# Expert blocks of 512 and 256 rows in place of 512 alone, with the weight splits moved between the activation and its rounding

## The chip, the cores and the metric

The kernel runs on one core of a Trainium2 chip. The metric is the device time of one execution in microseconds (us). The engines are named as the profile names them: PE (TensorE, matrix products), PEld (its weight loads), DVE (VectorE), ACT (ScalarE), POOL (GpSimd) and SP (SyncE, which here only issues DMAs).

## What is computed

The input is 64 clips, each padded and cut into 64 patches of 256 values, so 4096 tokens. Cut to what matters, the reference is:

```python
h = tokenise(x)                                   # patches @ W + b, layer norm
h = h + attention(layernorm(h))                   # 16 heads, hyperbolic distance, softmax(-distance)
xf = layernorm(h)                                 # [4096, 256]
probs = softmax(xf @ router_w + router_b)         # 4 experts
top_p, top_i = top_k(probs, 2); top_p /= top_p.sum()
h_e = silu(xf @ w1[e]) * (xf @ w3[e])             # 256 -> 1024, each of 4 experts
out = h + sum_e gate[:, e] * (h_e @ w2[e])        # 1024 -> 256
```

Each token goes to its two best experts, so the expert part has 8192 real rows. How many of them fall to each expert is known only at run time.

## The kernel before

**Two phases.** `attention_phase` walks over 16 pairs of 128-token tiles. For each pair it writes the attention result to `out` and scatters every normalised token row twice into `rows`, a DRAM buffer with one region for each expert. Behind the rows of each region SP writes padding rows (`write_padding`), whose token number points at a dump area behind the output. `mixture_phase` then runs the experts block by block. Each phase is one block of engine programs, and the second begins when all engines have left the first.

**The table.** When the counts are known, DVE works out, in a chain of small instructions each of which waits for the one before (`link`), which expert and which first row each block has. It casts the result to integers (L790). SP reads the table to address its loads of rows and weights. POOL's last scatter of `rows` (L1002) waits for the padding (`pad_out`).

**A block.** There are `BLOCKS` = (8192 + 4 * 511) // 512 = 19 blocks of 512 rows, enough for any split among the experts. A block's weights are loaded anew: eight chunks `wa` of 256 KB and eight chunks `wb` of 128 KB. All products are made in three single-pass terms: each operand is split into a high part (ACT rounds it, `high`, L1177: `wah`, `wbh`, `xh`, `hh`) and the rest (DVE subtracts, `low`, L1180: `wal`, `wbl`, `xl`, `hl`). For each of the eight chunks `c` of 128 hidden units:

- PE makes `hidden(i, c)`, twelve matmuls at L1140 with 512 moving columns, six into the bank of the first product and six into that of the second. Then it makes `output(i, c - 2)` (LAG is 2), twelve matmuls at L1156 with 256 moving columns, three for each 128-row tile. After chunk 5 it transposes the rows of the next block, eight matmuls at L1126.
- ACT applies Silu to the first product (`act1`, L1217), waits for DVE's `hid`, rounds it to `hh`, then rounds a chunk of the next block's `wa` and a chunk of `wb`. After `hh` of chunk 6 it also rounds the next block's `xh`, and at chunk 1 it scales half of the previous block's output rows (`rows_out`, `oy`, L1209).
- DVE multiplies to get `hid` (L1276), waits for `hh`, makes `hl`, then `wal` and `wbl`, with `xl` and its half of `oy` (L1267) at the same places.
- POOL works out the gates, and adds the finished `oy` to `out` by indirect DMA, one for each 128-row tile (L1322). It waits for the adds of one block before it goes on.
- SP loads the weights of the block after next, each as its buffer comes free (waits at L87), and that block's rows `xg` behind chunk 6.

The order on each engine is the order of the program, and the engines meet only through semaphores. A first-product bank can be written again when the Silu two chunks back is done, a second-product bank when the `hid` two chunks back is done. The loops run over two blocks a turn.

Of the kernel before, what the change touches and what calls it, by code (L numbers as in the profile page):

```python
# [35 lines left out]
BLOCKS = (2 * TOKENS + EXPERTS * (BLOCK - 1)) // BLOCK  # L36
# [8 lines left out]
for _name, _width in (("ident", 128), ("onerow", 128), ("tri", 128), ("ones", 128), ("row_q", 1), ("row_y", 1),  # L45
                      ("after", 16), ("before", 16), ("region", 4), ("steps", 9), ("number", 2),
                      ("blockno", BLOCKS), ("eps_tok", 1), ("eps_ln", 1), ("one", 1), ("dump", 4)):
    C[_name] = (_at, _at + _width)
    _at += _width
# [3 lines left out]
def constants():  # L53
# [20 lines left out]
    put("steps", np.arange(9) * BLOCK)  # L74
    put("number", p[:, None] + np.arange(2) * 128)
    put("blockno", np.arange(BLOCKS))
# [44 lines left out]

class Shared:
# [17 lines left out]
    def load_rows(self, sp, rows, i, par):  # L140
        r = sp.value_load(self.table[0:1, bass.ds(i + BLOCKS, 1)], min_val=0, max_val=EXPERTS * REGION)  # L141
        sp.dma_start(self.xg[par][:, :, :], rows[bass.ds(r, BLOCK), :].rearrange("(s p) n -> p s n", p=128))\  # L142
          .then_inc(self.x_in[par], 16)

    def expert(self, sp, i):
        return sp.value_load(self.table[0:1, bass.ds(i, 1)], min_val=0, max_val=EXPERTS - 1)
# [8 lines left out]
def attention_phase(nc, patches, w_tok, vecs, w_qkv, w_o, w_r, consts, w13, w2, out, rows, shared):  # L155
    with ExitStack() as ctx:
# [80 lines left out]
        cmpb = sb("cmpb", [128, 4, 9])  # L237
        nb = sb("nb", [128, 4])
        cum = sb("cum", [128, 4])
        past = sb("past", [128, 4, BLOCKS])  # L240
        be = sb("be", [128, BLOCKS])
        bs = sb("bs", [128, 3, BLOCKS])
        brow = sb("brow", [128, BLOCKS])
        bt1 = sb("bt1", [128, BLOCKS])
        bt2 = sb("bt2", [128, BLOCKS])
# [32 lines left out]
        def _(sp):  # L278
# [9 lines left out]
            def write_padding():  # L288

                sp.wait_ge(S["pad_ready"], 1)  # L290
                sp.wait_ge(S["padrow_ready"], 1)
                for e in range(EXPERTS):
                    end = sp.value_load(padrow[0:1, e:e + 1], min_val=e * REGION, max_val=e * REGION + TOKENS - 2 * TILE)
                    for at, tiles in ((0, 4), (BLOCK, 2)):
                        sp.dma_start(rows[bass.ds(end + at, tiles * 128), :].rearrange("(s p) n -> p s n", p=128),
                                     pad[:, 0:tiles, :]).then_inc(S["pad_out"], 16)

                sp.dma_start(rows[EXPERTS * REGION:EXPERTS * REGION + BLOCK, :].rearrange("(s p) n -> p s n", p=128),
                             pad[:, :, :]).then_inc(S["pad_out"], 16)
# [23 lines left out]
            e = shared.expert(sp, 0)  # L323
# [186 lines left out]
        def _(dve):  # L510
# [249 lines left out]
            def link(ins):  # L760
# [4 lines left out]
            dve.wait_ge(S["slot_step"], SLOTTED * (PAIRS - 1) + BASED)  # L765
            link(dve.tensor_tensor(cnt[:, :], base[:, :], k("region"), ALU.subtract))
# [3 lines left out]
            link(dve.tensor_copy(cum[:, 0:1], nb[:, 0:1]))  # L770
            for e in range(1, 4):
                link(dve.tensor_tensor(cum[:, e:e + 1], cum[:, e - 1:e], nb[:, e:e + 1], ALU.add))
            link(dve.tensor_tensor(past[:, :, :], k("blockno").unsqueeze(1).to_broadcast([128, 4, BLOCKS]),
                                   cum[:, :].unsqueeze(2).to_broadcast([128, 4, BLOCKS]), ALU.is_ge))
            link(dve.tensor_tensor(be[:, :], past[:, 0, :], past[:, 1, :], ALU.add))
            link(dve.tensor_tensor(be[:, :], be[:, :], past[:, 2, :], ALU.add))
            link(dve.tensor_tensor(bs[:, :, :], past[:, 0:3, :], nb[:, 0:3].unsqueeze(2).to_broadcast([128, 3, BLOCKS]),
                                   ALU.mult))
            link(dve.tensor_tensor(bt1[:, :], k("blockno"), bs[:, 0, :], ALU.subtract))
            link(dve.tensor_tensor(bt1[:, :], bt1[:, :], bs[:, 1, :], ALU.subtract))  # L780
            link(dve.tensor_tensor(bt1[:, :], bt1[:, :], bs[:, 2, :], ALU.subtract))
            link(dve.tensor_scalar(bt1[:, :], bt1[:, :], float(BLOCK), None, ALU.mult))
            link(dve.tensor_scalar(bt2[:, :], be[:, :], float(REGION), None, ALU.mult))
            link(dve.tensor_tensor(brow[:, :], bt1[:, :], bt2[:, :], ALU.add))

            link(dve.tensor_scalar(bt1[:, :], brow[:, :], -1.0, float(EXPERTS * REGION), ALU.mult, ALU.add))
            link(dve.tensor_tensor(bt2[:, :], bt1[:, :], past[:, 3, :], ALU.mult))
            link(dve.tensor_tensor(tabf[:, BLOCKS:2 * BLOCKS], brow[:, :], bt2[:, :], ALU.add))
            link(dve.tensor_copy(tabf[:, 0:BLOCKS], be[:, :]))
            dve.tensor_copy(shared.table[:, :], tabf[0:1, :]).then_inc(S["tab_ready"], 1)  # L790
# [3 lines left out]
            link(dve.tensor_copy(chosen[:, :, 3], past[:, 2, :]))  # L794

# [157 lines left out]
        def _(pool):  # L953
# [7 lines left out]
            def step(i, par):  # L961
# [35 lines left out]
                if isinstance(c, int) and c == PAIRS - 1:  # L997
                    pool.wait_ge(S["pad_out"], 16 * (2 * EXPERTS + 1))
# [8 lines left out]
def mixture_phase(nc, rows, w13, w2, consts, out, shared):  # L1007


    with ExitStack() as ctx:  # L1010
# [32 lines left out]
        LAST = BLOCKS - 1  # L1043
# [5 lines left out]
        def walk_blocks(eng, body):  # L1049
            body(0, 0, 0, True, False)  # L1050
            body(1, 1, 0, False, False)
            with eng.Fori(0, (LAST - 2) // 2) as n:
                for s in range(2):
                    body(2 * n + 2 + s, s, n + 1, False, False)
            body(LAST, LAST % 2, LAST // 2, False, True)

        @block.sync
        def _(sp):
# [4 lines left out]
            shared.load_rows(sp, rows, 0, 0)  # L1063
            e = shared.expert(sp, 0)
# [5 lines left out]
            def load_x(i, par):  # L1070

                wait(sp, S["t_done"], i - 1)
                wait(sp, S["tok_ready"], i - 1)
                wait(sp, S["gsel_ready"], i - 1)
                shared.load_rows(sp, rows, i, par)
# [12 lines left out]
            def expert(i):  # L1088
                return shared.expert(sp, i)

            load_x(1, 1)
            e = expert(1)
# [5 lines left out]
            def body(j, par, e1, e2):  # L1098
                for c in range(FCH):
                    if e2 is not None:  # L1100
                        load_wa(j + 2, e2, c)
                    if AHEAD + c < FCH:
                        load_wb(j + 1, e1, AHEAD + c)
                    elif e2 is not None:
                        load_wb(j + 2, e2, AHEAD + c - FCH)
                    if c == 6 and e2 is not None:
                        load_x(j + 2, par)
            body(0, 0, expert(1), expert(2))
            with sp.Fori(0, (LAST - 2) // 2) as n:
                for s in range(2):  # L1110
                    j = 2 * n + 1 + s
                    body(j, (1 + s) % 2, expert(j + 1), expert(j + 2))
            body(LAST - 1, (LAST - 1) % 2, expert(LAST), None)

        @block.tensor
        def _(pe):
            pe.wait_ge(S["ident_in"], 16)

            def transpose_x(i, par, loads):

                pe.wait_ge(x_in[par], 16 * loads)
                wait(pe, S["xh_ready"], KC * i)
                wait(pe, S["xl_ready"], KC * i)
# [265 lines left out]
```

## Time and profile before

| | before |
|---|---|
| time, median of 3 runs | 1175.57 us (1174.53 to 1176.5) |
| the profiled execution | 1177.8 us, its span 1176.0 us |
| PE, PEld busy | 1076.8 us (92%), 876.9 us (75%) |
| DVE, ACT, POOL busy | 749.3, 684.2, 299.4 us |
| chain that ended last | PE L1140 36%, PE L1156 19%, PE L1126 2% |
| DMA | 107.79 MB, mean 92 GB/s |

The profile is one execution with the start and the duration of each instruction. A row that ends in brackets also says how long the engine had been idle and who released it. Durations of matmuls overlap, since they are pipelined, so the pace of PE is read from the distance between starts. The distance between the starts of neighbours on ACT and DVE is likewise shorter than the duration printed for one.

### The profile page before, as it was taken

The numbers are of one execution on the slowest core, as the hardware profiler recorded it, in microseconds if no ns is written. First come the engines' busy times: TensorE is split into PE (matmuls) and PEld (weight loads), VectorE is DVE, ScalarE is ACT, GpSimd is POOL, SyncE is SP. The second block draws the span as 40 slices with busy tenths as digits, with TensorE's granted clock in tenths as the row PEclk, the third lists the DMA queues.
The fourth block names the chain that finished last, engine by engine and source line by source line (L and its number), as shares of the span: only waits on it lengthen the run. The fifth ranks groups of instructions, "written<-read, shape, count | busy, mean of one in ns | idle before, by whom it ended". The sixth has DMA issues, their size and how long they took to land.

```text
span 1176.0 us, 27997 instructions
## 1 busy us (share of the span) xinstructions
PE 1076.8 (92%) x9304; PEld 876.9 (75%) x9304; DVE 749.3 (64%) x1647; ACT 684.2 (58%) x1174; POOL 299.4 (25%) x481
## 2 busy tenths in 40 slices
PE   5899999999999986189999999999999999999994
PEld 3566666666666654168888888888888888888884
DVE  2588888887888875366555566555556655555641
ACT  3677777777777875255545545554555555455541
POOL 0023333232333433202122222212222221222222
PEclk8899999999999986589999999999999999999997
DMA  2001111111111111584354455445445543544311
GB/s 86 28 29 47 54 58 45 63 45 45 45 47 53 38 48 47 176 275 122 114 131 118 120 130 130 119 113 132 115 122 130 130 120 111 129 117 122 76 18 18
DMA packets 81714, 107.79 MB, mean 92 GB/s; under 512 B 8704, under 2 KB 55424, under 8 KB 81664
## 3 DMA queue, kind: packets, MB, share of 16 engines
q1 hardware_dynamic: 67648, 88.51, 24.7%
q0 software_dynamic: 14016, 18.62, 8.5%
q8 instruction: 30, 0.49, 0.2%
q14 instruction: 20, 0.16, 0.0%
HBM read 76.31 MB, written 26.59 MB: 88 GB/s over the span
## 4 chain that ended last, share of the span: by engine, by line
PE 56%; POOL 1%; DMA 0%; issue 0%; DVE 0%; SPq 0%; ACT 0%; DVEq 0%; POOLq 0%
PE PB L1140 36%; PE PB L1156 19%; PE PB L1126 2%; POOL result L1322 1%; DMA xg<-rows 0%; DVE xl L1180 0%; ACT xh L1177 0%; DVE oy L1267 0%; SPq L141 0%; DVEq L1010 0%; SPq L1059 0%; SPq L142 0%; POOLq L93 0%; POOLq L87 0%; SPq L1062 0%
## 5 line engine op out<-in xcount | busy, mean ns | idle before, releaser
L1322 POOL DMA_INDIRECT result<-oy,tok x76 | 133.6, 1758 | 443.9 <-DVE oy L1267 403.9
L1140 PE MATMUL PB<-xh,wah 128*128 128x512 f32 x608 | 240.7, 396 | 2.1 <-DVE xl L1180 2.1
L1140 PE MATMUL PB<-xl,wah 128*128 128x512 f32 x608 | 239.0, 393 | 0.0
L1140 PE MATMUL PB<-xh,wal 128*128 128x512 f32 x608 | 237.3, 390 | 0.0
L1177 ACT ACTIVATE hh<-hid 128x512 fp32r<-128x512 f32 x152 | 96.0, 632 | 224.7 <-DVE hid L1276 224.7
L1276 DVE TENSOR_TENSOR hid<-PB,act 128x512 f32<-128x512 f32 x152 | 105.2, 692 | 150.8 <-ACT act L1217 118.7
L1180 DVE TENSOR_TENSOR hl<-hid,hh 128x512 fp32r<-128x512 f32 x152 | 105.3, 693 | 111.3 <-ACT hh L1177 111.3
L1156 PE MATMUL PB<-wbh,hl 128*128 128x256 f32 x608 | 172.1, 283 | 0.0
L1156 PE MATMUL PB<-wbl,hh 128*128 128x256 f32 x608 | 172.0, 283 | 0.0
L1156 PE MATMUL PB<-wbh,hh 128*128 128x256 f32 x608 | 171.2, 282 | 0.0
L1217 ACT ACTIVATE act<-PB 128x512 f32<-128x512 f32 x152 | 90.9, 598 | 82.5 <-PE PB L1140 82.5
L1140 PEld LDWEIGHTS PB<-xh,wal 128*128 128x128 f32 x608 | 114.6, 189 | 25.0
L1140 PEld LDWEIGHTS PB<-xh,wah 128*128 128x128 f32 x608 | 115.3, 190 | 22.4 <-ACT wah L1177 2.5
L1140 PEld LDWEIGHTS PB<-xl,wah 128*128 128x128 f32 x608 | 115.2, 189 | 18.4
L1156 PEld LDWEIGHTS PB<-wbl,hh 128*128 128x128 f32 x608 | 116.1, 191 | 5.8
L1156 PEld LDWEIGHTS PB<-wbh,hh 128*128 128x128 f32 x608 | 116.1, 191 | 5.8
L1156 PEld LDWEIGHTS PB<-wbh,hl 128*128 128x128 f32 x608 | 116.1, 191 | 0.0
L1180 DVE TENSOR_TENSOR wal<-wa,wah 128x512 fp32r<-128x512 f32 x152 | 103.8, 684 | 14.1 <-ACT wah L1177 14.0
L474 PE MATMUL PS<-K 128*128 128x512 f32 x192 | 100.8, 651 | 0.0
L1177 ACT ACTIVATE wah<-wa 128x512 fp32r<-128x512 f32 x152 | 94.1, 620 | 2.4 <-DMA wa<-in_w 2.4
L972 POOL TENSOR_TENSOR t<-mask 128x2 f32<-128x2 f32 x16 | 3.1, 196 | 284.6 <-DVE mask L688 284.6
L400 PE MATMUL PS<-tq,tk 32*64 32x128 f32 x2048 | 45.3, 310 | 21.9 <-ACT tk L846 19.4
(150 smaller groups left out, 1785.7 us busy)
## 6 DMA issues: line engine op xcount, KB each, us to landing
wa<-in_w SPq DMA_DIRECT2D x152, 256.0 KB, 2.8
wb<-in_w SPq DMA_DIRECT2D x152, 128.0 KB, 2.5
xg<-rows SPq DMA_DIRECT2D x19, 528.0 KB, 3.8
pt<-in_patches SPq DMA_DIRECT2D x16, 256.0 KB, 2.6
held<-h SPq DMA_DIRECT2D x16, 256.0 KB, 2.3
result<-x SPq DMA_DIRECT2D x16, 256.0 KB, 2.2
rows<-pad SPq DMA_DIRECT2D x5, 528.0 KB, 3.4
result<-oy,tok POOLq DMA_INDIRECT x76, 4.4
```

The lines of the kernel that those rows point to most:

```text
L400: mm = pe.matmul(PS[64 * c:64 * c + 64, D + r, m * 128:(m + 1) * 128], tk[row, u, m, 64 * c:64 * c + 64], tq[row, u, 2 * m + c, :, :].rear ...
L474: pe.matmul(PS[:, bank, :], k("ident"), K[:, 0:512], start=True, stop=True)
L972: link(1, pool.tensor_tensor(t2[:, :, 0:1], mask[p.par][:, :, 0:1], mask[p.par][:, :, 1:2], ALU.add))
L1126: mm = pe.transpose(PS[:, T + c, r * 128:(r + 1) * 128], xg[par][:, r, c * 128:(c + 1) * 128], ident[:, :])
L1140: mm = pe.matmul(PS[:, bank + c % 2, :], a[:, c, w, m, :], b[:, m, :], start=(m == 0 and t == 0), stop=(m == KC - 1 and t == 2))
L1156: mm = pe.matmul(PS[:, O + r // 2, (r % 2) * DM:(r % 2 + 1) * DM], a[:, c % 4, r * 128:(r + 1) * 128], b[:, c, :], start=(c == 0 and t == ...
L1177: act.activation(dst, src, ACT.Copy).then_inc(S[ready], 1)
L1180: dve.tensor_tensor(dst, src, hi.bitcast(F32), ALU.subtract).then_inc(S[ready], 1)
L1217: act.activation(act1[:, c % 2, :], PS[:, H1 + c % 2, :], ACT.Silu).then_inc(S["act1_ready"], 1)
L1276: dve.tensor_tensor(hid[:, c % 2, :], PS[:, H3 + c % 2, :], act1[:, c % 2, :], ALU.mult)\
L1322: pool.indirect_dma_start(out[:, :], bass.IndirectOffsetOnAxis(ap=tok[par][:, t, :], axis=0), oy[:, t, :], None, compute_op=ALU.add).then_ ...
```

## The change

The 8192 rows are now covered by `WHOLES` = 13 blocks of 512 rows and `HALVES` = 9 blocks of 256 rows. An expert gives its full 512s to whole blocks until all thirteen are used, and the rest goes to half blocks. Blocks 0 to 4 are whole, then half and whole ones alternate from block 5 (half) to block 21 (half, the last). A half block has 256 moving columns in `hidden`, two row tiles in `output`, four transposes, and one `oy` on each of ACT and DVE. Its weights are the same. The table is computed in a longer chain. The padding is four DMAs of 512 rows and one of 256, in place of four of 512, four of 256 and one of 512. On ACT and DVE the split of the next block's `wa` chunk moves from behind `hh`/`hl` to between Silu (or `hid`) and `hh` (or `hl`).

```diff
-BLOCKS = (2 * TOKENS + EXPERTS * (BLOCK - 1)) // BLOCK
+HALF = BLOCK // 2
+WHOLES = -(-(2 * TOKENS - EXPERTS * (BLOCK - 1)) // BLOCK)
+HALVES = (2 * TOKENS - WHOLES * BLOCK + EXPERTS * (HALF - 1)) // HALF
+BLOCKS = WHOLES + HALVES
...
+        half = i >= 5 and i % 2 == 1
+        self.tiles = 2 if half else 4
+        self.width = 128 * self.tiles
+        self.per = self.tiles // 2
...
-                    for at, tiles in ((0, 4), (BLOCK, 2)):
-                        sp.dma_start(rows[bass.ds(end + at, tiles * 128), :].rearrange("(s p) n -> p s n", p=128),
-                                     pad[:, 0:tiles, :]).then_inc(S["pad_out"], 16)
+                    sp.dma_start(rows[bass.ds(end, 2 * HALF), :].rearrange("(s p) n -> p s n", p=128),
+                                 pad[:, :, :]).then_inc(S["pad_out"], 16)
...
+            for i in range(5):
+                body(Part(i - 1) if i else None, Part(i), Part(i + 1))
+            with eng.Fori(0, HALVES - 1) as n:
+                body(Part(4, n), Part(5, n), Part(6, n))
+                body(Part(5, n), Part(6, n), Part(7, n))
+            body(Part(BLOCKS - 2), LAST, None)
...
-                            mm = pe.matmul(PS[:, bank + c % 2, :], a[:, c, w, m, :], b[:, m, :],
+                            mm = pe.matmul(PS[:, bank + c % 2, 0:b.width], a[:, c, w, m, :], x[b.par][:, m, 0:b.width],
...
-                for r in range(4):
-                    for t, (a, b) in enumerate(((hh, wbh), (hh, wbl), (hl, wbh))):
+                for r in range(b.tiles):
+                    col = r % b.per
+                    for t, (a, w) in enumerate(((hh, wbh), (hh, wbl), (hl, wbh))):
...
-                    act.activation(act1[:, c % 2, :], PS[:, H1 + c % 2, :], ACT.Silu).then_inc(S["act1_ready"], 1)
+                    act.activation(act1[:, c % 2, 0:b.width], PS[:, H1 + c % 2, 0:b.width], ACT.Silu)\
+                       .then_inc(S["act1_ready"], 1)
+                    if not b.last:
+                        split_a(after.i, c)
                     act.wait_ge(S["hid_ready"], n + 1)
                     wait(act, S["o_done"], n - 3)
-                    high(act, hid[:, c % 2, :], hh[:, c % 4, :], "hh_ready")
...
-                    if not last:
-                        split_a(i + 1, c)
```

DVE's part of the body has the same move. The table, cut to the lines that differ in kind:

```diff
-            link(dve.tensor_tensor(cmpb[:, :, :], cnt[:, :].unsqueeze(2).to_broadcast([128, 4, 9]),
-                                   k("steps").unsqueeze(1).to_broadcast([128, 4, 9]), ALU.is_gt))
-            link(dve.tensor_reduce(nb[:, :], cmpb[:, :, :], AX.X, ALU.add))
+            link(dve.tensor_tensor(cmpw[:, :, :], cnt[:, :].unsqueeze(2).to_broadcast([128, 4, 8]),
+                                   k("steps").unsqueeze(1).to_broadcast([128, 4, 8]), ALU.is_ge))
+            link(dve.tensor_reduce(wholes[:, :], cmpw[:, :, :], AX.X, ALU.add))
...
+            link(dve.tensor_scalar(cumw[:, :], cumw[:, :], float(WHOLES), None, ALU.min))
...
+            link(dve.tensor_tensor(cmph[:, :, :], rest[:, :].unsqueeze(2).to_broadcast([128, 4, 6]),
+                                   k("halfsteps").unsqueeze(1).to_broadcast([128, 4, 6]), ALU.is_gt))
+            link(dve.tensor_reduce(halves[:, :], cmph[:, :, :], AX.X, ALU.add))
...
             link(dve.tensor_copy(chosen[:, :, 3], past[:, 2, :]))
...
+            link(dve.tensor_reduce(brow[:, :], bt2[:, :, :], AX.X, ALU.add))
...
+            dve.tensor_copy(shared.table[:, :], tabf[0:1, :]).then_inc(S["tab_ready"], 1)
```

Before, 21 linked instructions stand ahead of the cast into `table` and the four that make `chosen` behind it. After, 44 stand ahead of it, `chosen` among them.

## Rows read from the trace of the kernel before

**Rows 1.** Page, parts 1 and 2: busy times, PE's slices and its granted clock

```profile
PE 1076.8 (92%) x9304; PEld 876.9 (75%) x9304; DVE 749.3 (64%) x1647; ACT 684.2 (58%) x1174; POOL 299.4 (25%) x481
PE   5899999999999986189999999999999999999994
PEclk8899999999999986589999999999999999999997
```

**Rows 2.** Busy time by stretch: stretch, length, PE PEld DVE ACT POOL, PEclk, DMA

```profile
440.00:460.00 20.00, 10.73 (x213) 8.34 (x206) 13.63 (x36) 13.55 (x19) 5.01 (x13) 0.75 0.14 49
509.00:511.00 2.00, 2.00 (x6) 1.57 (x5) 1.22 (x2) 1.18 (x3) 0.00 (x0) 0.50 1.04 377
800.00:840.00 40.00, 40.00 (x236) 35.50 (x235) 23.55 (x41) 20.18 (x41) 8.96 (x13) 1.00 0.49 124
```

**Rows 3.** Chain that ended last, in order of time: start, length, what

```profile
605.40 2.75 PE PB L1140 x12
...
674.03 2.75 PE PB L1140 x12
...
1156.29 4.32 PE PB L1156 x36
```

**Rows 4.** PE in order of time: start, duration, line, operands, form

```profile
508.07 0.63 PE L1140 MATMUL PB<-xl,wah 128*128 128x512 f32 x1
...
511.06 0.56 PE L1140 MATMUL PB<-xh,wal 128*128 128x512 f32 x1
...
801.89 0.40 PE L1140 MATMUL PB<-xh,wah 128*128 128x512 f32 x1
...
804.64 0.28 PE L1156 MATMUL PB<-wbh,hh 128*128 128x256 f32 x1
...
805.95 0.29 PE L1156 MATMUL PB<-wbh,hl 128*128 128x256 f32 x1
```

**Rows 5.** DVE, then ACT, in order of time, around chunk 6

```profile
811.94 1.28 DVE L1180 TENSOR_TENSOR xl<-PB,xh 128x512 fp32r<-128x512 f32 x2
813.14 0.68 DVE L1180 TENSOR_TENSOR wal<-wa,wah 128x512 fp32r<-128x512 f32 x1
813.74 0.42 DVE L1180 TENSOR_TENSOR wbl<-wb,wbh 128x256 fp32r<-128x256 f32 x1
814.12 0.69 DVE L1276 TENSOR_TENSOR hid<-PB,act 128x512 f32<-128x512 f32 x1
...
812.16 0.63 ACT L1177 ACTIVATE wah<-wa 128x512 fp32r<-128x512 f32 x1
812.68 0.42 ACT L1177 ACTIVATE wbh<-wb 128x256 fp32r<-128x256 f32 x1
812.99 0.60 ACT L1217 ACTIVATE act<-PB 128x512 f32<-128x512 f32 x1
```

**Rows 6.** The end of the attention phase, in order of time

```profile
464.12 1.05 POOL L1002 DMA_INDIRECT rows<-xrow,ihi  x1 [0.86 <-POOL ilo L995]
...
482.67 0.19 DVE L766 TENSOR_TENSOR cnt<-base,K 128x4 f32<-128x4 f32 x1 [1.40 <-POOL base L978]
...
487.27 0.17 DVE L790 CAST table<-tabf 1x38 int32<-1x38 f32 x1
...
488.01 1.04 POOL L1002 DMA_INDIRECT rows<-xrow,ihi  x1 [2.71 <-DMA rows<-pad]
...
488.17 0.91 SPq L149 DMA_DIRECT2D wa<-in_w  x2
...
491.88 0.96 POOL L1002 DMA_INDIRECT rows<-xrow,ilo  x1 [0.30 <-issue]
498.38 0.34 SPq L1059 DMA_DIRECT2D identb<-in_consts  x1
```

**Rows 7.** POOL in order of time: the adds of one block, and what follows

```profile
929.25 1.61 POOL L1322 DMA_INDIRECT result<-oy,tok  x1 [21.80 <-DVE oy L1267]
...
940.74 0.30 POOL L1306 CAST tok<-xg 128x4 uint32<-128x4 f32 x1 [3.43 <-DMA result<-oy,tok]
```

**Rows 8.** The end of the kernel, in order of time

```profile
1160.32 0.28 PE L1156 MATMUL PB<-wbh,hl 128*128 128x256 f32 x1
...
1160.64 0.88 DVE L1267 TENSOR_SCALAR oy<-PB,gate 128x256 f32<-128x256 f32 x2 [2.17 <-PE PB L1156]
1162.41 1.56 POOL L1322 DMA_INDIRECT result<-oy,tok  x1 [20.23 <-DVE oy L1267]
...
1167.99 1.55 POOL L1322 DMA_INDIRECT result<-oy,tok  x1 [0.30 <-issue]
```

More of the change, by code:

```diff
@@ L779, in _ @@
[L779 to L784, printed above, removed]
@@ L1096, in _, with body @@
                 load_wb(1, e, c)
-            def body(j, par, e1, e2):
+            def body(b1, b2):
+                e1 = shared.expert(sp, b1)
+                e2 = None if b2 is None else shared.expert(sp, b2)
                 for c in range(FCH):
-                    if e2 is not None:
-                        load_wa(j + 2, e2, c)
+                    if b2 is not None:
+                        load_wa(b2.i, e2, c)
                     if AHEAD + c < FCH:
[L1103 to L1113, printed above, removed]
+                        load_wb(b1.i, e1, AHEAD + c)
+                    elif b2 is not None:
+                        load_wb(b2.i, e2, AHEAD + c - FCH)
+                    if c == 6 and b2 is not None:
+                        load_x(b2)
+            for i in range(3):
+                body(Part(i + 1), Part(i + 2))
+            with sp.Fori(0, HALVES - 1) as n:
+                body(Part(4, n), Part(5, n))
+                body(Part(5, n), Part(6, n))
+            body(Part(BLOCKS - 2), LAST)
+            body(LAST, None)
         @block.tensor
@@ L1210, in rows_out, with body @@
+            def rows_out(b):
+                act.wait_ge(S["o_done"], FCH * (b.i + 1))
+                act.wait_ge(S["gate_ready"], b.i + 1)
+                wait(act, S["added"], 32 * b.pairs)
+                for r in range(b.per):
+                    act.activation(oy[:, r, :], PS[:, O, r * DM:(r + 1) * DM], ACT.Copy, scale=gate[b.par][:, r:r + 1])\
                        .then_inc(S["oy_act"], 1)
-            def body(i, par, half, first, last):
+            def body(before, b, after):
@@ L1227, in body @@
+                    if c == LAG - 1 and not b.first:
+                        rows_out(before)
+                    if c == 6 and not b.last:
+                        split_x(after)
                     if AHEAD + c < FCH:
-                        split_b(i, AHEAD + c)
-                    elif not last:
-                        split_b(i + 1, AHEAD + c - FCH)
+                        split_b(b.i, AHEAD + c)
+                    elif not b.last:
+                        split_b(after.i, AHEAD + c - FCH)
@@ L1334, in program @@
+            gates(Part(0))
+            for i in range(1, 5):
+                gates(Part(i))
+                scatter(Part(i - 1))
+            with pool.Fori(0, HALVES - 1) as n:
+                gates(Part(5, n))
+                scatter(Part(4, n))
+                gates(Part(6, n))
+                scatter(Part(5, n))
+            gates(LAST)
+            scatter(Part(BLOCKS - 2))
+            scatter(LAST)
 def program(nc, patches, w_tok, vecs, w_qkv, w_o, w_r, w13, w2, consts, out):
```

292 lines of the change are left out of this document (153 added, 139 removed).

## The prediction, made before the changed kernel ran

> **What bounds the kernel now.** I read the page first: PE is busy for 92% of the span, DVE for 64%, ACT for 58% [rows 1]. PE's slices show two phases with a hole between them, and in the second phase every slice is full at the full granted clock. So the expert phase, from about 507 us to the end, is one unbroken run of PE. The stretch from 800 to 840 us says the same in numbers: PE busy for 40.00 of 40.00 us at clock 1.00, DVE for 23.55, ACT for 20.18, the DMA engines for 0.49 [rows 2]. The chain that ended last repeats one piece of twelve matmuls; the same piece is met again 674.03 - 605.40 = 68.63 us later, and no wait lies between the two [rows 3]. The reader is to see that this is two blocks, 34.31 us each, and that only fewer or shorter PE instructions can shorten it, until DVE or ACT come to stand in the way.
>
> **The price of a matmul.** Durations overlap, so I take distances between starts. Twelve 512-column matmuls lie between 801.89 and 804.64, which is 0.229 us each. Between 804.64 and 805.95 lie eleven steps of the 256-column kind, 0.119 us each [rows 4]. A chunk is 12 x 0.229 + 12 x 0.119 = 4.18 us, eight of them 33.44, and the eight transposes take the remaining 0.87. Both kinds have the same 128 x 128 stationary operand and the same data type, so a `hidden` matmul cut to 256 columns has the form of an `output` matmul, and I price it at 0.119.
>
> **Term 1, the blocks on PE.** A half block has 96 + 48 = 144 matmuls at 0.119, 17.16 us, and four transposes, 0.44: 17.6 us. That is 51% of a whole block for half the rows. Six whole blocks go, nine half ones come: 6 x 34.31 = 205.9 against 9 x 17.6 = 158.4, a gain of **47.5 us**. In rows of work this is 9728 against 8960.
>
> **Term 2, the weight splits and the half blocks.** The work on the weights is per block, not per row, so here the cover shrinks. Distances on DVE are 0.60 for 512 elements and 0.38 for 256; on ACT 0.52 and 0.31 [rows 5]. A half chunk costs DVE `hid` 0.38, `wal` 0.60, `hl` 0.38, `wbl` 0.38 = 1.74 us, and ACT 1.45, under PE's 18 x 0.119 = 2.14. In a half block DVE adds two `xl` of a whole block (1.20) and two `oy` (0.88): 16.0 us against 17.6 of PE, or 19.0 with the two whole `output` steps that its body inherits. DVE is thus at 84% there. Its throughput suffices; the order decides. With the new order ACT rounds `wah` while DVE multiplies, and DVE subtracts `wal` while ACT rounds `hh`. The moved `wah` waits for the second product, behind which `hh` had to wait anyway. In whole blocks this is worth nothing on PE, since the waits that it fills were covered.
>
> At one place the cover is gone: chunk 6 of a half block, where `xh` and `xl` of the following whole block are made. Time 0 is the end of its second product. DVE runs `hid` at 0; `wah` ends at 0.63, `wal` starts then, `hl` at about 1.23 (`hh` ended at 0.94, no wait), the two `xl` at 1.61 and 2.21; the last ends at 2.9. PE's last matmul of that product started at -0.28, and it still has 6 + 12 + 6 matmuls ahead of the next block: -0.28 + 25 x 0.119 = 2.7 us. With three or four handoffs of 0.04 us, as from the end of PE's last matmul (1160.32 + 0.28) to DVE's start at 1160.64 [rows 8], the stall is **0.35 us**, eight times, **2.8 us**. The bounds are 0, if PE's side is a little longer, and 8 x 1.0 = 8 us, if one more 512-element subtraction falls ahead of it. I take the hand-worked value. In a whole block PE has 5.4 us of work there and DVE is done after 3.1.
>
> **Other queues in a half block.** POOL: from the first add of a whole block to the next operation are 940.74 - 929.25 = 11.5 us [rows 7]. A half block's body begins with four groups of twelve 256-column steps (5.7 us) before the last row sums of the whole block ahead of it are there, and 1.8 us later its adds start [rows 8]: they end at 19.0. The half block's own `oy` is written at 168 x 0.119 = 20.0 in the last block and at some 26 in the others. Cost 0, at most 1 at the end. SP: a half block needs the same 16 weight loads, which SP issues 0.91 - 0.34 = 0.57 us apart [rows 6], 9.1 us of 17.6, so a few microseconds of table reads still fit. DMA: 3.15 MB of weights and up to 0.54 MB of rows in 17.6 us are some 210 GB/s, where the trace shows 377 GB/s in one stretch [rows 2]. Each load is asked for a whole block ahead. Cost 0.
>
> **Term 3, the end.** The last block is a half: one `oy` instead of two on each engine (0.44 us), and two adds fewer, each (1167.99 - 1162.41) / 3 = 1.86 us apart [rows 8]. Gain **4.2 us**.
>
> **Term 4, the seam of the phases.** Two things change and only the later one counts. The table: 21 links took 487.27 - 482.67 = 4.60 us, 0.219 each; 44 take 9.6, so the cast starts at 492.3, SP's two loads 0.9 later and end at 494.1. The padding: POOL's scatter waited 2.71 us for it where 0.86 is usual [rows 6]; with 2.4 MB instead of 3.7 MB it should be there in time, which brings POOL forward by up to 1.85. The second phase starts at 498.38, which is 5.5 us behind POOL's last scatter. If that distance is mainly the landing of POOL's data, POOL still decides and 1.85 us are gained. If it counts from the last engine whoever it is, SP's 494.1 puts the start at 499.6, a loss of 1.3. I take a gain of **0.5**, between the ends, and keep both.
>
> **The sum.** -47.5 + 2.8 - 4.2 - 0.5 = -49.4 us. The profiled execution took 1177.8 us (span 1176.0), so it would take 1128.4. The median of the runs is 2.2 us lower, 1175.57, which gives **1126.2 us**.
>
> **Rivals.**
>
> *A. DVE and ACT set the pace of the half blocks.* If handoffs and PSUM reads make a half chunk slower than its 2.14 us, DVE carries a delay into chunk 6, where it has no slack. For it: 84% load and a two-way dependence (`hid` to `hh` to `hl`, `wah` to `wal`). Against it: 0.4 us of slack in each ordinary chunk. One 512-element and two 256-element steps late per pair are 1.3 us more, 8 x 1.3 = 10: **1137 us**. Chance 0.18.
>
> *B. PE's clock falls at each stall.* The granted clock was 0.50 in the first microseconds of the phase, behind a long pause, and a mean of 0.75 over a stretch of the attention phase with many pauses [rows 2]. At 0.50 the 512-column matmuls stood (511.06 - 508.07) / 7 = 0.427 us apart [rows 4], and nine of them passed so. A relapse like it costs 9 x 0.198 = 1.8 us; at eight seams of a half and a whole block 14 us: **1141 us**. Against it: a stall of 0.35 us is far shorter than the pauses in those rows. Chance 0.07. The Trainium skill speaks for B: "TensorE: Matmul & The Clock Gate", section "Why this matters for your kernels", advises for products with fewer than 512 rows to pad them up or to reorder the loop, because the clock otherwise falls again between bursts. By that rule padded 512 blocks would be the better shape and the time would be B's; the trace has 256-column matmuls in every chunk at clock 1.00, but none of its stretches is made of them alone.
>
> *C. A narrower `hidden` matmul does not cost half.* This one ends slower than before. The place is the 96 `hidden` matmuls of a half block, 864 in all. Should each cost more than 0.119 + 49.4 / 864 = 0.176 us, the gain is gone, and at the full 0.229 it would be 1126 + 864 x 0.110 = **1221 us**. Against it is the 0.119 of the `output` matmuls. What could do it is the change of the bank or the waits ahead of each group, which have shown no gap so far. Chance 0.02.
>
> *D. No stall at all and the seam at its best*, 2.8 + 1.35 us less: **1122 us**. Chance 0.08, beside 0.65 for the forecast (1123 to 1132).
>
> **Range and chances.** From D to B: 1121 to 1142 us holds all but C and a few hundredths. A difference of 0.2% (2.4 us) is about what a measurement of this kernel can tell from no change. Faster 0.97, same 0.01, slower 0.02.
>
> **What would show it.** In the profile after: twelve `hidden` matmuls of a half block 1.43 us apart end to end, a pair of a whole and a half block every 52.2 us, PE's waits for `xl` eight times some 0.35 us and nothing else, clock 1.00 throughout, last PE instruction to the end 4 us nearer. A is right if DVE has no idle time in half blocks and PE waits over 1 us a pair; B if the granted clock leaves 1.00 behind block 5; C if `hidden` starts stand more than 0.12 apart. The prediction is wrong by more than its range if a wait of PE for weights, `act1` or `oy` appears that none of the terms has.

## The result, and the profile after

The changed kernel took **1131.25 us** (median of 4 runs, 1130.26 to 1131.64), the kernel before beside it 1176.03 us (1174.53 to 1178.32). The ratio is 0.9616, 95% interval 0.9599 to 0.9634: 44.8 us less. The forecast was 49.4 us less, 1126.2 us, with a range of 1121 to 1142.

First parts 1 and 2 of the changed kernel's page, with the lines that answer to [rows 1]:

```profile
span 1129.6 us, 29015 instructions
PE 1034.2 (92%) x9436; PEld 855.5 (76%) x9436; DVE 773.0 (68%) x1765; ACT 715.0 (63%) x1273; POOL 283.9 (25%) x487
PE   5899999999999997529999999999999999999996
PEclk8899999999999999559999999999999999999998
```

PE executes more matmuls in less time. DVE's and ACT's shares rise, since the splits of the weights are made for 22 blocks instead of 19. The granted clock is 1.00 in every stretch of 20 us from 520 to 1120 us, so the half blocks did not lower it. Busy time by stretch (columns as in [rows 2]), both from the alternating part:

```profile
700.00:740.00 40.00, 40.00 (x261) 36.61 (x260) 26.96 (x52) 24.73 (x52) 8.03 (x8) 1.00 0.51 133
800.00:840.00 40.00, 39.57 (x244) 35.41 (x243) 26.20 (x50) 23.39 (x48) 4.76 (x10) 1.00 0.50 132
```

The first holds no seam of a half and a whole block, the second one: there 0.43 us of PE are missing. PE's waits of the expert phase, summed by what it waited for, and then the same piece of the chain that ended last in two pairs on end, as in [rows 3]:

```profile
PE PB L1178 <- DMA xg<-rows: 20.4, 1, 20.4
PE PB L1192 <- DVE xl L1233: 5.7, 9, 2.1
```

```profile
720.25 2.77 PE PB L1192 x12
...
773.05 2.77 PE PB L1192 x12
```

A pair of a whole and a half block takes 773.05 - 720.25 = 52.8 us. Of the nine waits for `xl`, one (2.1 us) is at the start of the phase and was there before; the other eight, 3.6 us together, stand where a whole block follows a half one, the seams that the prediction spoke of. PE waits for nothing else in the blocks.

**Where the time went.** The spans of the two profiled executions differ by 1176.0 - 1129.6 = 46.4 us, in five pieces, each the distance between the same two events in [rows 4], [rows 6], [rows 8] and the rows below:

| piece | before | after | difference |
|---|---|---|---|
| start to `cnt` (untouched attention phase) | 482.67 | 481.57 | -1.1 |
| `cnt` to the first DMA of the expert phase | 15.71 | 13.87 | -1.8 |
| from there to PE's first `hidden` matmul | 9.13 | 9.08 | -0.1 |
| first `hidden` to last `output` matmul | 652.8 | 614.0 | -38.8 |
| last `output` matmul to the end | 15.7 | 11.1 | -4.6 |

The first piece I do not count as an effect of the change: the work ahead of `cnt` differs in the padding alone, and over the thirteen kernels profiled here `cnt` started anywhere between 479.75 and 482.67. The other pieces lie where the prediction looked for them.

The seam of the phases, in order of time:

```profile
481.57 0.20 DVE L791 TENSOR_TENSOR cnt<-base,K 128x4 f32<-128x4 f32 x1 [1.45 <-POOL base L1029]
...
485.05 1.04 POOL L1053 DMA_INDIRECT rows<-xrow,ihi  x1 [0.84 <-POOL ilo L1046]
...
488.92 0.96 POOL L1053 DMA_INDIRECT rows<-xrow,ilo  x1 [0.30 <-issue]
...
491.05 0.17 DVE L845 CAST table<-tabf 1x44 int32<-1x44 f32 x1
491.95 0.91 SPq L170 DMA_DIRECT2D wa<-in_w  x2
...
495.44 0.34 SPq L1111 DMA_DIRECT2D identb<-in_consts  x1
```

POOL no longer waits for the padding (0.84 us idle where it was 2.71), and its last scatter starts 7.35 us behind `cnt` instead of 9.21. The table is cast 9.48 us behind `cnt` instead of 4.60. The expert phase still begins 6.5 us behind the start of POOL's last scatter.

Chunk 6 of a half block, in order of time, and PE at the seam behind it:

```profile
744.73 0.38 ACT L1270 ACTIVATE act<-PB 128x256 f32<-128x256 f32 x1 [1.01 <-PE PB L1192]
...
745.13 0.28 PE L1192 MATMUL PB<-xh,wal 128*128 128x256 f32 x1
...
745.51 0.42 DVE L1330 TENSOR_TENSOR hid<-PB,act 128x256 f32<-128x256 f32 x1 [1.00 <-ACT act L1270]
745.59 0.63 ACT L1230 ACTIVATE wah<-wa 128x512 fp32r<-128x512 f32 x1 [0.48 <-PE PB L1192]
...
746.26 0.69 DVE L1233 TENSOR_TENSOR wal<-wa,wah 128x512 fp32r<-128x512 f32 x1 [0.33 <-ACT wah L1230]
...
746.87 0.42 DVE L1233 TENSOR_TENSOR hl<-hid,hh 128x256 fp32r<-128x256 f32 x1
...
747.20 1.28 DVE L1233 TENSOR_TENSOR xl<-PB,xh 128x512 fp32r<-128x512 f32 x2
...
748.01 0.28 PE L1209 MATMUL PB<-wbh,hl 128*128 128x256 f32 x1
...
748.72 0.49 PE L1192 MATMUL PB<-xh,wah 128*128 128x512 f32 x1 [0.43 <-DVE xl L1233]
```

The last matmul of the second product ended at 745.13 + 0.28 = 745.41. ACT and DVE had both idled for 1.0 us ahead of it, and then everything of the chunk stands in one chain: `wah`, `wal`, `hl`, `xl`, `xl`, and PE starts 3.3 us behind that end. It could have started at 748.13, one step behind its last `output` matmul.

### The profile page after: what moved, and what is told of

Read it like the earlier page. It is cut to its first block, busy times and chain, and to the rows that moved or that the text cites. A ratio compares the mean times of both kernels' runs of the same rounds, so it can differ in the third digit from the quotient of the medians.

```text
span 1129.6 us, 29015 instructions
## 1 busy us (share of the span) xinstructions
PE 1034.2 (92%) x9436; PEld 855.5 (76%) x9436; DVE 773.0 (68%) x1765; ACT 715.0 (63%) x1273; POOL 283.9 (25%) x487
## 4 chain that ended last, share of the span: by engine, by line
PE 52%; DVE 1%; issue 1%; ACT 1%; DMA 0%; POOL 0%; SPq 0%; DVEq 0%; ACTq 0%; POOLq 0%
PE PB L1192 34%; PE PB L1209 17%; PE PB L1178 1%; DVE xl L1233 1%; ACT wah L1230 0%; DMA xg<-rows 0%; POOL result L1378 0%; DVE hl L1233 0%; ACT xh L1230 0%; DVE oy L1321 0%; SPq L162 0%; DVEq L1313 0%; SPq L1111 0%; DVE wal L1233 0%; ACTq L91 0%
## 5 line engine op out<-in xcount | busy, mean ns | idle before, releaser
L1192 PE MATMUL PB<-xh,wah 128*128 128x512 f32 (+1 forms) x704 | 248.5, 353 | 5.7 <-DVE xl L1233 5.7
L1192 PE MATMUL PB<-xl,wah 128*128 128x512 f32 (+1 forms) x704 | 245.4, 349 | 0.0
L1192 PE MATMUL PB<-xh,wal 128*128 128x512 f32 (+1 forms) x704 | 244.5, 347 | 0.0
L1330 DVE TENSOR_TENSOR hid<-PB,act 128x512 f32<-128x512 f32 (+1 forms) x176 | 102.4, 582 | 180.3 <-ACT act L1270 141.2
L1270 ACT ACTIVATE act<-PB 128x512 f32<-128x512 f32 (+1 forms) x176 | 89.8, 510 | 108.5 <-PE PB L1192 105.3
L1192 PEld LDWEIGHTS PB<-xh,wal 128*128 128x128 f32 x704 | 133.9, 190 | 17.5
L1192 PEld LDWEIGHTS PB<-xl,wah 128*128 128x128 f32 x704 | 134.5, 191 | 12.8
L1230 ACT ACTIVATE hh<-hid 128x512 fp32r<-128x512 f32 (+1 forms) x176 | 95.3, 542 | 25.1 <-DVE hid L1330 16.4
L1233 DVE TENSOR_TENSOR hl<-hid,hh 128x512 fp32r<-128x512 f32 (+1 forms) x176 | 102.2, 581 | 10.7 <-ACT hh L1230 7.6
L1233 DVE TENSOR_TENSOR wbl<-wb,wbh 128x256 fp32r<-128x256 f32 x176 | 73.3, 418 | 2.4 <-ACT wbh L1230 2.4
```

The source lines that it names most:

```text
L1192: mm = pe.matmul(PS[:, bank + c % 2, 0:b.width], a[:, c, w, m, :], x[b.par][:, m, 0:b.width], start=(m == 0 and t == 0), stop=(m == KC - 1 ...
L1230: act.activation(dst, src, ACT.Copy).then_inc(S[ready], 1)
L1233: dve.tensor_tensor(dst, src, hi.bitcast(F32), ALU.subtract).then_inc(S[ready], 1)
L1270: act.activation(act1[:, c % 2, 0:b.width], PS[:, H1 + c % 2, 0:b.width], ACT.Silu)\
L1330: dve.tensor_tensor(hid[:, c % 2, 0:b.width], PS[:, H3 + c % 2, 0:b.width], act1[:, c % 2, 0:b.width], ALU.mult).then_inc(S["hid_ready"], 1)
```

## Experiments

The expectations speak of a theory and its rivals. Theory: PE's phase is longer than forecast mainly because of the chain at chunk 6, which takes longer than I had worked out. The rivals were that DVE has not the throughput for half blocks, that a half block costs PE more, and that the seam of the phases behaves otherwise.

**1. The splits behind again, blocks as in the change.**

```diff
-                    if not b.last:
-                        split_a(after.i, c)
                     act.wait_ge(S["hid_ready"], n + 1)
...
                     if c == 6 and not b.last:
                         split_x(after)
+                    if not b.last:
+                        split_a(after.i, c)
```

The same on DVE.

> The blocks of the change, but on ACT and DVE the split of wa stands behind hh and hl again, as in the kernel before. In the changed kernel a pair of a whole and a half block takes 52.82 us, of which PE stands still for about 0.7 us at the half-to-whole seam. Theory (a chain at chunk 6, fed by DVE's order): in the old order a half chunk costs DVE hid 0.42, the wait for hh, 0.46 to hl's start, then 0.38 + 0.60 + 0.38, together 2.24 us against 2.14 of PE, so DVE comes into chunk 6 late by some 0.7 to 1.5 us and the seam grows by about 1 us: 8 us in all, about 1139 us (1136 to 1142). Rival (the stall at the seam is only wal standing ahead of xl): with wal behind xl the seam shrinks by 0.6 us eight times: about 1126.5 us. Rival 2 (the order is worth nothing, as in whole blocks): 1131 us.

Measured: 1134.32 us, ratio 0.9635 (0.9611 to 0.9659), 3.1 us more than the changed kernel in the medians; PE's phase, from the first `hidden` to the last `output` matmul, is 4.0 us longer in the profile (618.0 against 614.0). The pair takes 53.34 us in the second round of the loop, 0.5 more than in the changed kernel, and PE waits 1.02 us for `xl` where it was 0.43. The sign is that of the theory, the size is 0.4 to 0.5 of the 8 us expected, and the time lies below the expected range. The rival with `wal` out of the way of `xl` is excluded as a whole, although that part of it acts: the chain loses the 0.61 us of `wal`, and since the wait still grew by 0.59, DVE's delay must put some 1.2 us on it.

**2. The order alone, on the 19 whole blocks.** The same move in the kernel before.

> The 19 blocks of 512 rows of the kernel before, with only the move of the wa split. Theory: in whole blocks PE has 5.4 us of work where DVE is done after 3.1, nothing waits, and the blocks stay 34.31 us apart: same as before, 1176 us within 0.2%. Rival (the order gives or costs something on PE of itself): another distance of the blocks, in either direction, over 0.1 us each, 2 us and more.

Measured: 1176.7 us, ratio 1.0002 (0.9991 to 1.0013). In whole blocks the order is worth nothing.

**3. The row splits first.**

```diff
                 for c in range(FCH):
                     n = FCH * b.i + c
+                    if c == 6 and not b.last:
+                        split_x(after)
...
-                    if c == 6 and not b.last:
-                        split_x(after)
```

On ACT and DVE.

> The changed kernel, with the splits of the next block's rows (xh on ACT, xl on DVE) moved from the end of chunk 6 to its beginning, ahead of Silu and hid. Theory (a chain at chunk 6): ACT waits 1.0 us and DVE 1.0 us there, the transposed rows are there already, so xl is ready over 1 us before PE asks for it; the eight stalls of about 0.7 us are gone and a pair takes 52.1 us: about 1125.5 us (1124.5 to 1127). Rival (DVE or ACT have not the throughput in half blocks): the delay comes out at another wait of PE, for act1, hid or hl, and the time stays at 1131 us. Rival 2 (a half block costs more on PE itself): the pair stays above 52.5 us without any wait of PE.

Measured: 1125.64 us, ratio 0.9551 (0.9518 to 0.9584), 5.6 us less than the changed kernel in the medians and 5.8 us in the spans. Only experiment 11, which adds to it, has a lower median. One of its four runs took 1120.57 us, 5 us less than the others, which is why its interval is wide. DVE and ACT around the start of chunk 6 of a half block, then PE at its end:

```profile
742.99 1.09 ACT L1230 ACTIVATE xh<-PB 128x512 fp32r<-128x512 f32 x2 [0.29 <-PE PB L1178]
...
743.63 1.29 DVE L1233 TENSOR_TENSOR xl<-PB,xh 128x512 fp32r<-128x512 f32 x2
...
744.83 0.41 DVE L1332 TENSOR_TENSOR hid<-PB,act 128x256 f32<-128x256 f32 x1
...
746.99 0.28 PE L1209 MATMUL PB<-wbh,hl 128*128 128x256 f32 x1
747.11 0.40 PE L1192 MATMUL PB<-xh,wah 128*128 128x512 f32 x1
```

`xl` is done at 744.92, 2.2 us before PE asks for it, in time in which both engines had idled. PE goes from 256 columns to 512 without a gap (0.12 us), and its only wait for `xl` is the one at the start of the phase. A pair takes 771.36 - 719.22 = 52.14 us:

```profile
719.22 2.77 PE PB L1192 x12
...
771.36 2.77 PE PB L1192 x12
```

So each seam cost 52.81 - 52.14 = 0.67 us. The rows give it as a delay of 748.72 - 748.13 = 0.59 and 0.10 more to the second matmul, which in a running stream stands 0.23 behind the first and here, at 749.05, 0.33.

**4. One more subtraction in the chain.**

```diff
                 wait(dve, S["h3_done"], FCH * (i - 1) + c + 1)
+                if c == 6:
+                    dve.tensor_tensor(spare[:, :], wa[:, c, :, :, :].rearrange("p b c d -> p (b c d)"),
+                                      wah[:, c, :, :, :].rearrange("p b c d -> p (b c d)").bitcast(F32),
+                                      ALU.subtract)
```

> The changed kernel with one more subtraction of 128x512 on DVE in chunk 6, ahead of wal, written to a buffer that nobody reads. Theory (a chain at chunk 6): it lies in the chain only where a whole block follows a half one, 8 x 0.61 = 4.9 us, and is hidden in the twelve whole blocks: about 1136.1 us, the seam at 1.3 us. Rival (throughput of DVE in half blocks with play between the engines): part of it is swallowed, 2 us or less. Rival 2 (DVE sets the pace everywhere): 21 x 0.61 = 12.8 us.

Measured: 1136.37 us, ratio 0.9658 (0.9634 to 0.9681), 5.1 us more than the changed kernel. PE behind the same seam:

```profile
749.05 0.49 PE L1193 MATMUL PB<-xh,wah 128*128 128x512 f32 x1 [1.04 <-DVE xl L1234]
```

A wait of 1.04 us where it was 0.43: the whole 0.61 comes through, in eight places, and none in whole blocks. The chain is the bound there, with no play. Eight times 0.61 are 4.9 us, and PE's phase is 4.9 us longer (618.8).

**5. A longer table.**

```diff
+            for _ in range(20):
+                link(dve.tensor_copy(tabf[:, 0:BLOCKS], be[:, :]))
             dve.tensor_copy(shared.table[:, :], tabf[0:1, :]).then_inc(S["tab_ready"], 1)
```

> The changed kernel with 20 more linked copies on DVE ahead of the cast of the table, 20 x 0.215 = 4.3 us. In the changed kernel SP's two weight loads end 11.29 us behind the start of cnt (481.57 to 492.86) and the second phase begins 13.87 us behind it; POOL's last scatter begins 6.51 us before that. Theory (the phase ends with its last engine, POOL at present, with 2.57 us or less between SP's end and the start): SP becomes the last, its loads end 15.6 us behind cnt, the second phase begins 15.7 to 18.2 us behind it, so 1.8 to 4.3 us later. Rival (a fixed 5.5 us behind the last engine whoever it is): 21.1 us behind cnt, 7.3 us later.

The seam in order of time:

```profile
480.45 0.19 DVE L791 TENSOR_TENSOR cnt<-base,K 128x4 f32<-128x4 f32 x1 [1.41 <-POOL base L1031]
...
487.79 0.96 POOL L1055 DMA_INDIRECT rows<-xrow,ilo  x1 [0.30 <-issue]
...
495.29 0.91 SPq L170 DMA_DIRECT2D wa<-in_w  x2
...
496.67 0.34 SPq L1113 DMA_DIRECT2D identb<-in_consts  x1
```

The phase begins 16.22 us behind `cnt`, 2.35 later than in the changed kernel, for a chain that is 4.45 longer. POOL's last scatter stands where it stood, 7.34 us behind `cnt`. The phase begins 0.47 us behind the end of SP's loads (495.29 + 0.91), so SP is now the last, and when it is, its price is half a microsecond. The single run took 1131.87 us, as the changed kernel did (1131.25): the reading is of the seam alone, and the later start is in part given back behind it, as the last section tells. The 5.5 us from the end of POOL's last scatter to the new phase belong to POOL, and are not what every last engine costs. The changed kernel had about 2.1 us to spare on the table's side.

**6. The padding as before**, nine DMAs and the wait for them, in the changed kernel.

> The changed kernel with the nine padding DMAs of the kernel before (3.7 MB) in place of five (2.4 MB). Theory (the gain at the seam of the phases is POOL's wait for the padding): POOL is idle for 2.7 us ahead of its last scatters again, and the distance from cnt to the second phase is 15.7 us as before instead of 13.87. Rival (the gain came from elsewhere, or varies from run to run): 13.9 us.

```profile
481.26 0.19 DVE L792 TENSOR_TENSOR cnt<-base,K 128x4 f32<-128x4 f32 x1 [1.41 <-POOL base L1030]
...
486.59 1.04 POOL L1054 DMA_INDIRECT rows<-xrow,ihi  x1 [2.71 <-DMA rows<-pad]
...
496.98 0.34 SPq L1112 DMA_DIRECT2D identb<-in_consts  x1
```

POOL idles 2.71 us again and the distance is 15.72 us, as in the kernel before. The gain at the seam is POOL's wait for the padding, all of it. The single run took 1132.23 us.

**7. PE's wait for the rows last.** In `hidden` the wait for `act1` moves ahead of those for `xh` and `xl`.

> The changed kernel, with PE's wait for act1 moved ahead of its waits for xh and xl at the start of hidden. In the changed kernel PE's first matmul behind the seam starts 0.24 us after the last xl ended, where other handoffs take 0.04. Theory (PE still has one more wait on a register's value to take behind the one that comes last): the distance falls by 0.05 to 0.15 us and the seam with it, about 1 us in all. Rival (it is the price of waking PE from any such wait): 0.24 us as it is.

At the corresponding seam `xl` ends at 746.52 and PE starts at 746.67:

```profile
745.24 1.28 DVE L1235 TENSOR_TENSOR xl<-PB,xh 128x512 fp32r<-128x512 f32 x2
...
746.67 0.47 PE L1194 MATMUL PB<-xh,wah 128*128 128x512 f32 x1 [0.34 <-DVE xl L1235]
```

That is 0.15 us where it was 0.24, and the wait is 0.34 instead of 0.43. So of the 0.2 us by which this handoff was longer than I took it to be, about half is one more wait that PE has to take behind the one that came last; the other half stays unexplained. Its single run took 1128.66 us; its span is 2.8 us shorter than that of the changed kernel, but 1.8 of them are an earlier `cnt`; the other 1.0 is what it gains, 0.12 a pair.

**8. Both edits together** (3 and 7).

> The two edits that shorten the seam together: the row splits ahead of Silu and hid in chunk 6, and PE's waits for the rows last. Theory: with the rows ready early nothing of the seam is left that the order of PE's waits could shorten, so it is the time of the rows-first kernel alone, 1125.6 us, within 0.2%, and a pair takes 52.13 us. Rival (the order of waits saves a little in every chunk, 176 of them): up to 0.1 us a chunk of a half block, 7 us less.

Measured: 1126.14 us, ratio 0.9569 (0.9556 to 0.9582), the same as experiment 3 within the error. The order of the waits pays only where PE waits.

**9. The row splits first, the weight splits behind.**

> Row splits first in chunk 6, but the split of wa behind hh and hl as in the kernel before. Theory (only the chain at chunk 6 ever reaches PE, and it is cut here): DVE's half chunk of 2.24 us is a little longer than PE's 2.16, the delay stays under the 1 us or more that xl now has, so the pair stays at 52.13 us and the time at 1125.6 us: the move of the wa split is then worth nothing. Rival (the move is what keeps DVE from falling behind): a stall for xl, act1 or hl of 0.3 us or more in each pair, 1128 us or more.

Measured: 1129.21 us, ratio 0.9591 (0.9576 to 0.9605), 3.6 us more than experiment 3. The theory as I had put it, that only the chain at chunk 6 ever reaches PE, falls here. PE has no stall at chunk 6 any more, but a new one in the following whole block, eight times: these blocks' first `output` matmul waits 0.26 us, and the pair takes 758.79 - 706.25 = 52.54 us, 0.4 more than in experiment 3. First the sum of PE's waits, then a half block's chunk on DVE:

```profile
PE PB L1209 <- DVE oy L1321: 2.1, 8, 0.3
```

```profile
737.50 0.42 DVE L1332 TENSOR_TENSOR hid<-PB,act 128x256 f32<-128x256 f32 x1
738.41 0.42 DVE L1233 TENSOR_TENSOR hl<-hid,hh 128x256 fp32r<-128x256 f32 x1 [0.48 <-ACT hh L1230]
738.93 0.69 DVE L1233 TENSOR_TENSOR wal<-wa,wah 128x512 fp32r<-128x512 f32 x1
...
739.88 0.42 DVE L1332 TENSOR_TENSOR hid<-PB,act 128x256 f32<-128x256 f32 x1
```

In the old order a half chunk takes DVE 2.38 us (I had 2.24) against 2.16 of PE, 0.48 of it idle. Over a half block the delay grows until DVE writes the block's `oy` too late for PE's first `output` step of the next block. With the new order DVE keeps PE's pace of 2.16 (in experiment 3 `hid` starts at 737.13 and 739.29). The move of the weight splits is thus worth 3.6 us with the rows first (3.2 in PE's phase) and 3.1 us in the change as it stands (experiment 1, 4.0 in PE's phase), in half blocks alone.

**10. The half blocks last**, thirteen whole ones ahead of them; within a block as in the change.

```diff
-        half = i >= 5 and i % 2 == 1
+        half = i >= WHOLES
```

The loops and the counts in `Part` follow from it.

> The changed kernel with its thirteen whole blocks first and its nine half ones last, orders within a block as in the change. Theory (a chain at chunk 6): the next block's xl is now 256 elements wide, each 0.23 us less, so the stall of 0.68 us falls to about 0.25, at eight seams of half and half: 3.4 us less than the changed kernel, about 1127.8 us (1126.5 to 1129). Rival (a whole block between them lets DVE and ACT catch up, and that is what the alternation is for): DVE's delay builds up over nine half blocks, PE waits for it in each, 1131 us or more.

Measured: 1128.44 us, ratio 0.9588 (0.9573 to 0.9603), 2.8 us less than the changed kernel. The time is the theory's, the mechanism only in part. There is no wait for `xl` at the seams of two half blocks (I had left 0.25 us each), but seven waits for `oy`:

```profile
PE PB L1219 <- DVE oy L1331: 1.2, 7, 0.2
```

That is the delay of the rival, but a small one that does not build up: all seven waits are 0.17 us. With the order of splits that the change has, alternating the blocks gives nothing: it makes each half block prepare a whole one, at the place with the least time for it. With the rows split first it may be otherwise, since alternating blocks then took 1125.64 us; half blocks last with the rows first were not tried.

**11. PE at work ahead of its first `hidden` matmul**, in the kernel of experiment 3. `busy(n)` makes n products of the 128 x 128 identity with itself, which nobody reads.

```diff
+            busy(7)
             transpose_x(Part(0))
+            busy(4)
             walk_blocks(pe, body)
```

The question was what the low clock at the start of the expert phase costs (see the next section).

> The rows-first kernel with eleven products of the 128x128 identity with itself on PE at the start of the expert phase, seven while PE waits for the first rows and four while it waits for their splits; nobody reads them. In the rows-first kernel the granted clock is 0.50 for 5.3 us of the first 36 hidden matmuls, which take 11.12 us in place of 8.24. Theory (the price of the start is the clock, and work of any kind on PE ahead of it raises it earlier): the 36 take 8.3 to 9.7 us and the kernel about 1123.8 us (1122.8 to 1124.8). Rival (the start is set by the weights that arrive over busy DMA engines, or by when the phase begins, and PE's own work ahead changes nothing): 11.1 us and 1125.6 us. Rival 2 (the products get in the way of the transposes): PE's first hidden matmul starts later, 1126 us or more.

Measured: 1123.92 us, ratio 0.9561 (0.9548 to 0.9574). By the medians that is 1.7 us less than experiment 3, by the ratios 0.1% more (0.9551 there), so the runs leave the effect on the whole open. PE in order of time:

```profile
504.50 0.47 PE L1192 MATMUL PB<-xh,wah 128*128 128x512 f32 x1 [0.71 <-DVE xl L1238]
...
509.82 0.39 PE L1192 MATMUL PB<-xh,wal 128*128 128x512 f32 x1
511.04 0.47 PE L1192 MATMUL PB<-xh,wah 128*128 128x512 f32 x1 [0.83 <-ACT act L1277]
```

The clock is 1.00 from the first `hidden` matmul on, and 24 of them start within 5.3 us. Then PE waits, for the first Silu, which stands on ACT behind the rounding of all eight `wa` chunks of block 0 and of five `wb` chunks. ACT in its turn idled 0.38 to 0.62 us ahead of each of the last four of these `wa` chunks, for their DMA, while the DMA engines were 0.95 to 1.05 busy (a share that the profile lets come out a little over 1). In experiment 3 twelve steps stood 0.43 us apart in place of 0.23, about 2.5 us with the first. Some 0.9 us of that went into this new wait: the first 36 `hidden` matmuls take 9.54 us in place of 11.12, within the 8.3 to 9.7 expected, and span less `cnt` is 1.4 us shorter (641.1 against 642.5).

## Why the prediction was right, and where it was off

**Forecast and range.** The direction, the order of size (44.8 of 49.4 us) and the range held. The time lay in the forecast's own case (1123 to 1132). Part of this is luck, since errors of both signs stand in the sum: PE's phase came out 5.9 us longer than forecast, the seam of the phases and the end 1.7 us shorter, and the attention phase happened to be 1.1 us shorter. For the profiled execution the forecast was 1128.4 us and it took 1131.53, which is 3.1 more. For the median it is 5.05 more, because I had put the median 2.2 us below the profiled execution as it was before; here it lies 0.3 below. That step failed too, by 1.9 us, and has nothing to do with the kernel.

None of the rivals came. A, DVE setting the pace (1137), is what experiment 1 approaches. B, the clock (1141), did not occur at any of the eight stalls: the granted clock is 1.00 throughout the alternating part. The rule of the Trainium skill on products of fewer than 512 rows ("TensorE: Matmul & The Clock Gate", section "Why this matters for your kernels"), read as I had read it, would have had B's time; these rows do not agree with that reading for a PE that pauses 0.4 us. C, a `hidden` matmul of 256 columns at over 0.176 us, is excluded by their distance of 0.120.

**Term 1, the blocks.** The step held in kind and was a little too small in size. I took 0.119 us a matmul; a half chunk of 18 takes 2.16 us, 0.120. The undisturbed pair of experiment 3 takes 52.14 us against 51.9 by my sum. That is some 1.8 us over eight pairs and 0.2 in the last block.

**Term 2, the seam of a half and a whole block.** The place, the chain, its number (eight) and that nothing else waits were right. The mis-sized term is the stall: 0.35 us forecast, 0.67 found, 5.5 us in all instead of 2.8. What was missing is in the rows of after: `wah` starts 0.18 us behind the end of the product, not at once; PE starts 0.24 us behind `xl`, which ended at 748.48 (746.67 - 746.52 = 0.15 with one wait less); and the second matmul costs 0.10 more. I had one price for every handoff, 0.04 us, from [rows 8], where one engine waits for one thing that comes last. The first seam was 0.2 longer still (a wait of 0.63).

**The order of the weight splits.** Its reason was right: it keeps DVE at PE's pace. I gave it no price of its own. It is worth 3.1 us in the medians (experiment 1), and in whole blocks nothing (experiment 2).

**Term 3, the end.** 4.2 us forecast, 4.6 measured for the piece. Against that, PE's last six matmuls began 0.25 us late (1117.45 to 1117.82, where 0.12 is usual), for which the sum had nothing:

```profile
1117.30 0.42 DVE L1233 TENSOR_TENSOR hl<-hid,hh 128x256 fp32r<-128x256 f32 x1 [0.48 <-ACT hh L1230]
...
1117.45 0.28 PE L1209 MATMUL PB<-wbh,hl 128*128 128x256 f32 x1
1117.82 0.36 PE L1209 MATMUL PB<-wbh,hh 128*128 128x256 f32 x1
...
1118.49 0.28 PE L1209 MATMUL PB<-wbh,hl 128*128 128x256 f32 x1
```

They read the `hl` that DVE finished at 1117.72, and in the last half block no other work of PE lies between.

**Term 4, the seam of the phases.** 0.5 us forecast, 1.84 measured, which is the favourable end of my bounds: POOL alone decided. The bound on the other side, 5.5 us behind whichever engine is last, was too careful; the price is 0.47.

**What came back.** Of those 1.84 us some 0.8 were lost again in the first microseconds of the expert phase. The first 36 `hidden` matmuls took 10.24 us before and 11.01 after (the first line is the kernel before):

```profile
507.51 10.24 PE PB L1140 x36
...
504.52 11.01 PE PB L1192 x36
```

The granted clock was 0.50 for longer: the steps of 0.42 us between starts ended 3.6 us behind the first matmul before, and 5.3 us behind it after. Stretches of the changed kernel:

```profile
506.00:508.00 2.00, 2.00 (x6) 1.59 (x5) 0.88 (x3) 1.10 (x2) 0.00 (x0) 0.50 1.07 358
508.00:510.00 2.00, 2.00 (x6) 1.54 (x5) 1.68 (x4) 1.67 (x5) 0.00 (x0) 0.50 0.95 329
```

In sum PE's phase came out 5.9 us longer than forecast: 2.7 from the seams and 0.2 from the first, 2.0 from the pace, 0.8 from the clock and the rest of 0.2 at the last wait. The seam of the phases and the end gave 1.7 us more than forecast, the attention phase 1.1 by chance, which leaves the 3.1 us of the profiled execution.

## What to carry to other kernels

Blocks of two sizes cut padded work where the engine that bounds has a price per row, but work per block (here the splits of the weights) is then done in less time, and the place to look at is where a small block prepares a large one: follow its chain, find idle time of the same engines ahead of it, and move the preparation there. An order of instructions that is worth nothing under one block size can be worth microseconds under another, so it has to be tried again with each. Where the time of two chains is worked out and compared, take the handoff's price from an engine that waits for several things, not from the shortest one seen. And carry a forecast from one profiled execution to another, or from median to median, but not across.

## What the runs showed that I had not expected

- Handoffs differ by a factor of six: 0.04 us from PE's last matmul to `oy`, 0.10 to `hid`, 0.18 to `wah`, 0.24 from `xl` to PE. One wait fewer behind the last one took 0.09 us off it (experiment 7).
- The low clock at the start of the expert phase lasts longer when the phase begins earlier. In the eight profiles with a seam of 13.86 to 13.88 us and nothing added on PE, the first 36 `hidden` matmuls took 10.93 to 11.12 us, in the four with a longer one (before, and experiments 2, 5 and 6) 9.99 to 10.24. Here is the changed kernel with the longer table, where the clock begins to rise one stretch earlier relative to the first matmul at 505.8:

```profile
508.00:510.00 2.00, 2.00 (x8) 1.56 (x7) 1.39 (x2) 1.23 (x3) 0.00 (x0) 0.72 0.94 319
```

Measured from `cnt` the picture is simpler. In these twelve profiles PE's first `hidden` matmul starts 22.9 to 25.4 us behind `cnt`, but the last of its steps of 0.42 us or so ends 28.2 to 28.7 us behind it in every one. The clock rose at about the same distance from the end of the attention phase, whenever the products of the expert phase began, so a phase that begins 1.84 us earlier spends about that much more of its time at 0.50, and that is where the 0.8 us went. What sets the moment stays open. Experiment 11 shows only that work of PE can move it: with eleven products of the 128 x 128 identity ahead of it, the clock was 1.00 at the first `hidden` matmul.
